# A decoder layer on one core: loops over batches written out, bank rings without padding, cross output projection in one bank, and a reordered pass

### Which function is being tuned?

```python
x = _layernorm(x + _L0_attn_ref(x, ...))        # 16 heads of 16, causal, with a bias from "lines"
x = _layernorm(x + _L0_xattn_ref(x, ctx, ...))  # 16 heads of 64 against 256 context rows of width 192
x = _layernorm(x + _L0_ffn_ref(x, ...))         # 32 experts of 256 slots, 4 for each token, and a shared one
...
# cross attention
q = query @ w_q; k, v = jnp.split(context @ w_kv, 2, axis=-1)
attn = softmax(einsum('bhqd,bhkd->bhqk', q, k) * SCALE)
return einsum('bhqk,bhkd->bhqd', attn, v).transpose(0, 2, 1, 3).reshape(B, NQ, INNER) @ w_out + b_out
```

### What was edited?

All passes, and all trips over the experts, are written out in Python, and every semaphore count and slice is a constant. A ring of banks goes on from one pass to the next at the bank where it stood; there are no pads and no drains for them, and the semaphore `queries_ready` gives way to a wait on `a_done`. The cross output projection (`out2`) is summed in one `o` bank, with matmuls of 256 columns and one addition of 512 columns, in place of four `d` units of 128 columns. In the order of steps, `gl` comes before the self attention's first step; the transposes of `x1` become a step of their own, with `keys` 3 between them and the query projection; `norm2` 1 comes at step 10 and not 12; `wide1` comes one step later.

```diff
@@ schedule
-    beside_next = {0: [("gl", 0), ("take_gl", 0)], 1: [("lines", 0)], 2: [("lines", 1)], 4: [("lines", 2)],
-                   5: [("norms", 0)], 9: [("proj", 0), ("take_proj", 0), ("wide1", 0)], 10: [("wide1", 1)],
-                   11: [("proj", 1), ("take_proj", 1), ("wide1", 2)], 12: [("wide1", 3)], 13: [("outer", 0)],
+    beside_next = {1: [("lines", 0)], 2: [("lines", 1)], 4: [("lines", 2)],
+                   5: [("norms", 0)], 9: [("proj", 0), ("take_proj", 0)], 10: [("wide1", 0)],
+                   11: [("proj", 1), ("take_proj", 1), ("wide1", 1)], 12: [("wide1", 2)], 13: [("wide1", 3), ("outer", 0)],
...
-                   12: [("norm2", 1)], 13: [("x2t", 0)], 14: [("shared", 0)], 15: [("gate", 0)], 16: [("choose", 0)],
+                   10: [("norm2", 1)], 13: [("x2t", 0)], 14: [("shared", 0)], 15: [("gate", 0)], 16: [("choose", 0)],
...
-    own = {16: [("keys", 0), ("keys", 1)], 17: [("sums", 0)], 18: [("keys", 2)], 19: [("turn_out", 0), ("keys", 3)]}
+    own = {16: [("keys", 0), ("keys", 1)], 17: [("sums", 0)], 18: [("keys", 2)], 19: [("turn_out", 0)]}
...
     steps += [("turn_heads", w) for w in range(4)]
+    if next_part:
+        steps += [("gl", 0), ("take_gl", 0)]
...
-            ("queries", 0), ("rest2", 0), ...
+            ("queries", 0), ("keys", 3), ("queries", 1), ("rest2", 0), ...
@@ plan
-        elif name == "out2":
-            d.append(("out2", n))
+        elif name == "out2" and n == 0:
+            o.append(("out2",))
...
-    d += [("pad", n) for n in range(-len(d) % RD)]
-    a += [("pad", n) for n in range(-len(a) % RA)]
-    assert len(o) % RO == 0
@@ class Pass
     def d_bank(self, *u):
-        return self.dn[u] % RD
+        return (self.d + self.dn[u]) % RD
...
-def passes(eng):
-    yield Pass(eng, "lead", BEFORE["lead"], None, None, None, None, 0)
-    yield Pass(eng, "first", BEFORE["first"], None, None, 0, None, 1)
-    with eng.Fori(1, B - 1) as i:
-        yield Pass(eng, "mid", BEFORE["mid"], COUNTS["mid"], i, i, i - 1, i + 1)
+def passes():
+    yield Pass("lead", BEFORE["lead"], None, None, 0)
+    yield Pass("first", BEFORE["first"], 0, None, 1)
+    for i in range(1, B - 1):
+        yield Pass("mid", [a + (i - 1) * b for a, b in zip(BEFORE["mid"], COUNTS["mid"])], i, i - 1, i + 1)
...
@@ TensorE
                     if p == 0:
-                        pe.wait_ge(queries_ready, u.x + 1)
+                        pe.wait_ge(a_done, u.a + RA)
...
-                    o, j, cols = d_free("out2", q), q // 2, slice(q % 2 * P, q % 2 * P + P)
-                    for k in range(8):
-                        mm = pe.matmul(o[:, 0:P], o2t[:, k, j * P:(j + 1) * P], wo_s[:, k, cols],
+                    o, j = o_bank("out2"), q // 2
+                    for k in range(q % 2 * 4, q % 2 * 4 + 4):
+                        mm = pe.matmul(o[:, j * D:(j + 1) * D], o2t[:, k, j * P:(j + 1) * P], wo_s[:, k, :],
                                        start=(k == 0), stop=(k == 7))
-                    mm.then_inc(d_ready, 1)
+                    if q == 3:
+                        mm.then_inc(o_ready, 1)
...
-                for units, ready_sem in ((u.dn, d_ready), (u.an, a_ready)):
-                    pads = len([k for k in units if k[0] == "pad"])
-                    if pads:
-                        pe.drain().then_inc(ready_sem, pads)
...
-            with pe.Fori(1, E // NE - 1) as i:
+            for i in range(1, E // NE - 1):
                 experts(i)
@@ ScalarE, after the query copies and at the end of a pass
-                        for p in range(len([k for k in u.an if k[0] == "pad"])):
-                            nc.scalar.copy(turn_a[:, p:p + 1], ident[:, 0:1]).then_inc(a_done, 1)
-                        act.drain().then_inc(queries_ready, 1)
@@ VectorE
-                    cols = slice(q % 2 * P, q % 2 * P + P)
-                    tt(y2[:, q // 2, cols], ready("out2", q)[:, 0:P], x1[:, q // 2, cols], ALU.add).then_inc(d_done, 1)
+                    if q == 3:
+                        dve.wait_ge(o_ready, u.o + (u.on["out2",] + 1))
+                        tt(y2[:, :, :].rearrange(flat), bank[u.o_bank("out2")][:, :], x1[:, :, :].rearrange(flat),
+                           ALU.add).then_inc(o_done, 1)
```

More of the change, by code:

```diff
@@ L114, in schedule @@
     tail = [("vproj", 0), ("outputs", 0), ("take_v", 0), ("out", 0), ("vals", 0), ("norm1", 0), ("vals", 1), ("place", 0),
-            ("queries", 0), ("rest2", 0), ("rest2", 1), ("rest2", 2), ("rest2", 3), ("place", 1), ("silu", 0), ("shared", 1), ("place", 2)]
-    steps += [k for k in tail if (cross_part if k[0] in ("place", "silu", "shared") else
+            ("queries", 0), ("keys", 3), ("queries", 1), ("rest2", 0), ("rest2", 1), ("rest2", 2), ("rest2", 3), ("place", 1), ("silu", 0), ("shared", 1), ("place", 2)]
+    steps += [k for k in tail if (cross_part if k[0] in ("keys", "place", "silu", "shared") else
                                   next_part if k[0] in ("vproj", "take_v", "rest2") else True)]
@@ L164, in plan @@
         elif name == "queries":
-            d.append(("x1t",))
-            a += [("q", c) for c in range(4)]
-        elif name == "out2":
-            d.append(("out2", n))
+            if n:
+                a += [("q", c) for c in range(4)]
+            else:
+                d.append(("x1t",))
+        elif name == "out2" and n == 0:
+            o.append(("out2",))
         elif name == "x2t":
@@ L178, in plan, with __init__ @@
             d.append(("pos",))
-    d += [("pad", n) for n in range(-len(d) % RD)]
-    a += [("pad", n) for n in range(-len(a) % RA)]
-    assert len(o) % RO == 0
     return [{u: n for n, u in enumerate(r)} for r in (d, a, o)]
 class Pass:
-    def __init__(self, eng, kind, before, each, i, s, x, n):
+    def __init__(self, kind, before, s, x, n):
         self.steps = schedule(kind)
         (self.dn, self.an, self.on), self.s, self.x, self.n = plan(self.steps), s, x, n
[L192 to L196, removed]
+        self.d, self.a, self.o = before
+        self.s16 = None if s is None else s * 16
+        self.x16 = None if x is None else x * 16
+        self.x4 = None if x is None else x * GROUPS
     def d_bank(self, *u):
-        return self.dn[u] % RD
+        return (self.d + self.dn[u]) % RD
     def a_bank(self, *u):
-        return RD + self.an[u] % RA
+        return RD + (self.a + self.an[u]) % RA
     def o_bank(self, *u):
-        return RD + RA + self.on[u] % RO
+        return RD + RA + (self.o + self.on[u]) % RO
 COUNTS = {k: [len(r) for r in plan(schedule(k))] for k in KINDS}
@@ L211 @@
 BEFORE["last"] = [a + b for a, b in zip(BEFORE["end"], COUNTS["end"])]
-def passes(eng):
-    yield Pass(eng, "lead", BEFORE["lead"], None, None, None, None, 0)
-    yield Pass(eng, "first", BEFORE["first"], None, None, 0, None, 1)
-    with eng.Fori(1, B - 1) as i:
-        yield Pass(eng, "mid", BEFORE["mid"], COUNTS["mid"], i, i, i - 1, i + 1)
-    yield Pass(eng, "end", BEFORE["end"], None, None, B - 1, B - 2, None)
-    yield Pass(eng, "last", BEFORE["last"], None, None, None, B - 1, None)
+def passes():
[3 more added lines that the diff above has]
+        yield Pass("mid", [a + (i - 1) * b for a, b in zip(BEFORE["mid"], COUNTS["mid"])], i, i - 1, i + 1)
+    yield Pass("end", BEFORE["end"], B - 1, B - 2, None)
+    yield Pass("last", BEFORE["last"], None, B - 1, None)
 def totals():
@@ L386, in build @@
                                                        sem("chosen_ready"))
-        queries_ready = sem("queries_ready")
         sgh_ready = sem("sgh_ready")
@@ L693, in vals, with turn_x1 @@
                         pe.drain().then_inc(ctx_used, 1)
-                def queries():
+                def turn_x1():
                     pe.wait_ge(x1_ready, 2 * u.s + 2)
@@ L702, in queries @@
                     mm.then_inc(d_ready, 1)
+                def queries():
                     vec_took("x1t")
@@ L856, in part_a @@
                     elif name == "queries":
-                        queries()
+                        (queries if n else turn_x1)()
                     elif name == "cross":
@@ L880, in part_a @@
                         places()
-                for units, ready_sem in ((u.dn, d_ready), (u.an, a_ready)):
-                    pads = len([k for k in units if k[0] == "pad"])
-                    if pads:
-                        pe.drain().then_inc(ready_sem, pads)
-            for u in passes(pe):
+            for u in passes():
                 part_a(u)
@@ L926, in experts @@
             def experts(i):
-                first = isinstance(i, int)
-                e0, i48 = (0, 0) if first else (pe.snap(NE * i), pe.snap(48 * i))
+                first = i == 0
+                e0, i48 = NE * i, 48 * i
                 for s in range(NE):
@@ L956, in ready @@
                     return bank[u.a_bank(*n)]
-                n4 = None if u.n is None else (u.n * 4 if isinstance(u.n, int) else act.snap(u.n * 4))
```

(48 more changed lines are left out.)

### Where does the old version spend its time?

How to read it: one execution, slowest core, us unless ns; L and a number is a source line. 1 busy time by engine, 2 the same in 40 slices (tenths; PEclk the granted TensorE clock), 3 DMA queues, 4 the chain that set the end, 5 groups by cost and what they waited for, 6 DMA issues and landing times.

```text
span 1154.6 us, 20814 instructions
## 1 busy us (share of the span) xinstructions
PE 966.5 (84%) x6483; PEld 689.6 (60%) x6483; DVE 701.9 (61%) x2173; ACT 528.5 (46%) x1608; POOL 351.1 (30%) x361
## 2 busy tenths in 40 slices
PE   3788898989898989999989899999999994799800
PEld 2545675757575757575657575756676563678700
DVE  5457576667666767675667666766665484233257
ACT  1355466455635563566346635564566251123200
POOL 1432003250425042504150325042500412477711
PEclk9779999999999999998999999999999996899955
DMA  8930000010001000100010001000100103689463
GB/s 269 410 157 11 16 1 2 19 44 0 0 18 44 0 0 18 44 0 0 18 44 0 0 18 44 0 0 9 44 2 1 37 12 126 181 278 296 143 255 132
DMA packets 48657, 77.90 MB, mean 67 GB/s; under 512 B 7488, under 2 KB 37504, under 8 KB 48400
## 3 DMA queue, kind: packets, MB, share of 16 engines
q1 hardware_dynamic: 38096, 51.98, 13.9%
q0 software_dynamic: 8192, 16.82, 4.1%
q10 hardware_dynamic: 2304, 8.39, 2.0%
HBM read 41.48 MB, written 35.72 MB: 67 GB/s over the span
## 4 chain that ended last, share of the span: by engine, by line
PE 56%; DVE 14%; issue 12%; POOL 7%; DMA 3%; ACT 3%; PEld 2%; PEldq 1%; DVEq 0%; POOLq 0%; ACTq 0%; SPq 0%
PE bank L722 6%; PE bank L680 5%; PE bank L766 5%; PE bank L777 4%; PE bank L651 4%; POOL by_token L1160 4%; PE bank L636 4%; PE bank L737 4%; PE bank L567 2%; PE bank L598 2%; PEld bank L708 2%; PE bank L619 2%; PE bank L628 2%; PE bank L708 2%; PE bank L804 2%
## 5 line engine op out<-in xcount | busy, mean ns | idle before, releaser
L1105 POOL TENSOR_TENSOR rn<-ss,powers 128x64 f32<-128x64 f32 x8 | 84.6, 10575 | 283.4 <-DVE ss L1291 283.4
L973 ACT ACTIVATE prpt<-bank,nm 128x256 f32<-128x256 f32 x256 | 117.9, 473 | 86.7 <-DVE nm L1384 86.7
L1329 DVE CUSTOM_DVE_ANT_0 abnl<-abnl,bank,nsgn 128x128 f32<-128x128 f32 (+1 forms) x256 | 95.3, 410 | 75.8 <-issue 56.8
L1384 DVE TENSOR_REDUCE nm<-bank 128x2 f32<-128x512 f32 x128 | 82.2, 684 | 70.6 <-PE bank L722 54.8
L964 ACT ACTIVATE prpt<-abnl,nm 128x128 f32<-128x128 f32 (+1 forms) x256 | 113.5, 447 | 3.2 <-DVE nm L1329 2.8
L992 ACT ACTIVATE abnl<-bank 128x384 f32<-128x384 f32 x128 | 62.3, 487 | 65.8 <-PE bank L628 64.9
L722 PE MATMUL bank<-kt,abnl 64*128 64x256 f32 x512 | 75.1, 413 | 15.2 <-ACT prpt L973 15.1
L1545 DVE COPY prpt<-bank 128x512 f32<-128x512 f32 x128 | 81.8, 679 | 0.0
L636 PE MATMUL bank<-cst,prpt 128*128 128x128 f32 x384 | 71.5, 297 | 10.7 <-ACT prpt L989 6.3
L722 PEld LDWEIGHTS bank<-kt,abnl 64*128 64x128 f32 x512 | 45.8, 192 | 49.0 <-ACT prpt L973 38.3
L737 PE MATMUL bank<-cst,prpt 128*128 128x128 f32 x512 | 73.8, 286 | 1.4 <-ACT prpt L973 1.2
(11 more groups left out here) (216 smaller groups left out, 2066.2 us busy)
## 6 DMA issues: line engine op xcount, KB each, us to landing
slots<-zero SPq DMA_DIRECT2D x16, 512.0 KB, 5.7
by_token<-zero SPq DMA_DIRECT2D x16, 512.0 KB, 5.7
prpt<-wgu SPq DMA_DIRECT2D x32, 256.0 KB, 3.4
qks<-wdn SPq DMA_DIRECT2D x32, 128.0 KB, 3.6
abnl<-slots SPq DMA_DIRECT2D x16, 256.0 KB, 4.0
wall_s<-slots SPq DMA_DIRECT2D x16, 256.0 KB, 4.3
prpt<-by_token ACTq DMA_DIRECT2D x8, 512.0 KB, 5.0
xp<-xT SPq DMA_DIRECT2D x8, 256.0 KB, 2.9
```

The source lines that it names most:

```text
L973: ins = nc.scalar.activation(pr[:, h % RING, j * T:(j + 1) * T], o[:, j * T:(j + 1) * T], ACT.Exp, bias=nm2[:, h % RING, j:j + 1], scale=1 ...
L1105: pool.tensor_tensor(rn[:, :], ss[:, :], powers[:, :], ALU.pow).then_inc(lines_done, 1)
L1329: ins = nc.vector.tensor_tensor_reduce(out=nl[:, h % RING, cols], in0=ab[:, h % RING, cols], in1=o[:, cols], scale=nsgn[:, HEAD[h]:HEAD[h] ...
```

### How fast was the old version?

| | |
|---|---|
| median of 3 runs | 1157.28 us (1156.88 to 1161.6) |
| the profiled execution | 1156.46 us, its span 1154.6 us |
| TensorE busy | 966.5 us (84%), granted clock 0.936 of full speed on average |
| VectorE busy | 701.9 us (61%) |
| ScalarE busy | 528.5 us (46%) |
| GpSimd busy | 351.1 us (30%) |
| chain that ended last | TensorE 56%, VectorE 14%, "issue" 12%, GpSimd 7% |

### Faster or slower?

The kernel after takes 1083.10 us (median of 4 runs, 1082.73 to 1083.51), the kernel before 1157.38 us in the same comparison.

The account below looks back on a forecast made before the run. TensorE was taken to bound the passes; about 5.7 us a mid pass, or 34 us over six, plus 4 us for first and end passes and 1 us for experts made 39 us, hence 1118 us, range 1104 to 1136 us.

Parts of the forecast that it names:

- `norm2` two steps earlier: Mid pass, before the `x2` transposes: moving `norm2` earlier should take most of TensorE's 1.36 us wait.
- The loop's edge: At the loop's edge, TensorE's waits of 0.74 us for pad copies and 2.04 us for cross softmax go: 2.8 us.
- `keys` 3 in the wait for `x1t`: Keys 3, moved from a full stretch into TensorE's wait for `x1t`, takes 0.86 us.
- `gl` ahead of the scores: The projection `gl`, put ahead of the first scores, fills 0.87 us of TensorE's idle time.
- the freed banks: Freeing four units of the `d` ring may give 0.3 us more a mid pass.
- the projection in one bank: Output projection: halving the count of output matmuls saves about 0.7 us a batch at best; 0.3 us counted a mid pass.
- The first and the end pass: First pass, with a loop edge and two of the moves, and end pass, with some: together 4 us.
- The trips over the experts: Expert trips, paced by GpSimd's stores, give perhaps 1 us.
- The rival: Longer programs meet 9 us of fetch waits every written-out mid pass: about 1172 us; held unlikely, slower at 0.03.

### Why was the prediction wrong?

The direction, the places and the bound were right; the size was half of what came, and the time fell below the range of 1104 to 1136 us.

**The main cause was missed.** The largest part of the gain is one reordering, the cast `wide1` (ScalarE turns a projected block into bfloat16) moved one step further behind the projection whose sum it reads. The forecast had no term for it. With that move alone undone in the kernel after, it takes 1118.8 us against 1083.1 us: 36 of the 74 us. Before, ScalarE reached the cast while VectorE had yet to write its input and stood idle 2.44 us. Later work of ScalarE was held behind it, so that VectorE stood 2.54 us and TensorE waited 0.43, 0.64, 0.43 and 1.36 us. The stretch from the first projection to the `x2` transposes fell from 12.76 to 9.32 us in each pass. The Trainium skill, "PSUM — Partial Sum Buffer", section "Engine vs sequencer instructions", says that the queues of ScalarE, VectorE and GpSimdE are strict FIFO; the 2.44 us wait with ready work behind it agrees.

**The step that failed: `norm2` two steps earlier should take most of the 1.36 us wait before the `x2` transposes.** The forecast took the longest wait, put it down to the late `norm2`, and gave the place 0.9 us. With `norm2` put back to its old step the kernel takes 1081.7 us, no slower than with the move. With only the cast put back, the stretch from the first projection to the `x2` transposes takes 12.45 us at full clock, with `norm2` put back too (and `gl` and `keys` 3) 13.01 us, and in the kernel after, with all of them moved, 9.32 us: at most 0.6 us was `norm2`'s, and 3.1 us the cast's. VectorE was late because ScalarE had been held, and the three smaller waits before belonged to the same chain. They stand in the trace of the kernel before, and the sum has only the largest.

**A term that was left out: the clock.** The sum took durations at full clock on both sides. In the kernel before, TensorE's granted clock fell within a pass to 0.5 of full speed, 1.2 instead of 2.4 GHz, for some us behind a cluster of waits. Its windows, with the columns of busy time and the granted clock as third from the end:

```profile
535.00:539.00 4.00, 4.00 (x27) 1.88 (x26) 1.61 (x7) 2.39 (x8) 0.00 (x0) 1.00 0.00 0
539.00:542.00 3.00, 1.20 (x9) 0.78 (x8) 1.88 (x9) 3.00 (x11) 0.00 (x0) 1.00 0.00 0
542.00:549.00 7.00, 7.00 (x29) 4.28 (x28) 4.46 (x16) 2.29 (x8) 2.57 (x4) 0.51 0.00 0
549.00:553.00 4.00, 4.00 (x34) 3.02 (x33) 2.10 (x13) 3.81 (x15) 0.70 (x2) 1.00 0.00 0
```

TensorE was busy 1.20 of 3.00 us and ran the next 7 us at half speed. Over five mid passes this cost 9.4 us before and nothing after. That the idle time causes it was shown by filling it. With `wide1` put back, four mid passes take 443.8 us; with matmuls of no use put into TensorE's waits they take 435.0 us at a clock of 1.00 throughout, where it was 0.97 or 0.98 in each of them, and the median goes from 1118.8 to 1109.5 us. Of the 36 us of `wide1` about 26 are waits and 9 the clock. The Trainium skill, "TensorE: Matmul & The Clock Gate", section "A second HAM failure mode: psum-queue depth-cycling", tells of a kernel in which short idle times between groups of matmuls made the clock go back and forth between its two levels. The trace agrees: no single wait in the middle of a pass was longer than 1.36 us.

**The loop's edge: right.** The return to the loop's start, the wait for pads and `keys` 3 in the wait for `x1t` were forecast at 3.7 us a pass; they gave 3.2 us. Not all went as forecast there: of the 2.04 us before the second cross scores, which should have gone whole, 0.99 us stayed. Written-out loops alone, with everything else as before, gave 11 us in all (1148.1 us).

**`gl` ahead of the scores, the freed banks and the projection in one bank: right in kind, too small.** Forecast at 1.1 us a pass, the stretch from the turning of the heads to the end of `out2` gave 2.0 us. With the old order kept, loops written out, rings and one bank gave 22 to 24 us together, 11 of them the loops; the part of the rings and that of the one bank stay open, since they were not run apart. The moves of `gl`, `keys` 3 and `norm2` gave 17 us together (1135.7 us with the whole old order, 1118.8 us with only the cast where it was). `gl` and `keys` 3 were not run by themselves, and what each is worth rests on the lengths of stretches.

**The first and the end pass: too small.** They were given 4 us, and 8.6 and 2.2 us went. Of the 8.6 us, 2.0 lie ahead of TensorE's first matmul and are not shown to come from the change. The first pass has the same self attention, with the same cast in it, and the sum had counted only its edge and two of the moves. The end pass has the earlier `norm2` but neither projection nor cast, and its 2.2 us stand against 8.9 us in a mid pass at full clock. Most of what the forecast missed is in the mid passes: it gave the six 34 us, and they gave 61.8. The trips over the experts were given 1 us; 0.3 us went from the last transposes to the end.

**The rival did not come.** Long straight programs were feared for instruction fetch. The instruction queues moved 1.13 MB after against 0.71 MB before, and the five intervals through the mid passes take 104.97 to 105.05 us, with no gap that would tell of it.

### What carries over to other kernels?

Where engines work through their programs in order, look for the instruction that waits for another engine while ready work stands behind it, and move it behind that work. Add up the small waits that follow such a place on every engine, for they can be one chain, and the engine that ends the last of them need not be its cause. Price TensorE's short waits twice, once as time and once as the clock that falls behind them: equal passes of unequal length in the kernel before are the sign of it.

### What did the runs show of the hardware?

- In the middle of a mid pass, a clock at half speed came behind waits that were each under 1.4 us, where TensorE was busy 1.20 of 3.00 us. It did not come in every such pass: equal passes of one execution took 113.84 and 117.46 us. The kernel with `wide1` put back spread over 13 us from run to run (1109.3 to 1122.7), the kernel after over 0.8 us.
- Matmuls of no use put into TensorE's waits, 24 a pass, made the kernel with `wide1` back faster by 9.3 us in the median, with a clock of 1.00.
- At the return to a loop's start VectorE stood 3.26 us before its first instruction, and written out it was ready when its input came. The whole gain of writing out the loops was 11 us of 1157.
- Idle time under "issue" can be a wait for another engine that the profile can't match while the count stands in a register: with constants, the 56.8 us before VectorE's custom operation appeared as waits for ScalarE and were no shorter (56.8 us beside 24.4 us for ScalarE before, 106.7 us for ScalarE written out).
